# Three layers of attention and experts: the first sequence ahead of the weights' preparation, mixing in four column groups, a bank per step in the last turn, and new order tables

### Which function is being tuned?

```python
# L0_attn: 16 heads of 64, causal softmax over keys        -> out
# L0_ffn : x + attention(layernorm, 3-tap causal conv, rotated q and k, 16 heads of 8)
#          x + experts (4, one chosen per row, Dff 512)
# L1_attn: 16 heads of 8, blockwise softmax whose blend is not the exact softmax:
def step(carry, jkv):
    m, l, o = carry
    ...
    l_new = l * jnp.exp(m - m_new) + p.sum(-1)
    ob = jnp.einsum('bqk,bkd->bqd', p, v_j)
    o = o + (ob - o) * (l / l_new)[..., None]
...
# L1_ffn : 4-bit rounding of activations and weights in blocks of 16 (quant_dequant), gate, up, down:
def fp4_linear(x, w):
    xq = fp4_quant_dequant(x)
    wq = fp4_quant_dequant(w)
    return jnp.einsum('bsk,nk->bsn', xq, wq)
```

### Which lines change?

1. Seven loads (`first`) stand ahead; the first turn runs on them alone. The other weight loads are issued behind the first input load, and `prepare` runs on each engine between the first and the second turn. GpSimd clears the two stacks instead of VectorE.
2. `mix1` uses four column groups of 32 with 128 columns each, instead of two with 256. The columns of the projection weights are loaded in a matching order, and VectorE's masking step covers 128 partitions by 128 elements.
3. In the last turn (`alone`) layer 1's steps take a bank each (`bank_b`) and drop the waits for the shared bank.
4. The order tables of the four engines are new; a step of VectorE's `shift1` moves into `running_max1`.

```diff
+def bank_b(alone, step, n=0):
+
+    if not alone:
+        return 7
+    return dict(keys1=7, queries1=6, values1=5, scores1=n, probs_T1=n, mix1=4 + n, project1=6,
+                gate1=n, up1=4 + n, transpose_hq=n)[step]
...
 ORDERS = dict(
     pe=[
-        ("kq", 0), ("divide", 0), ("kq", 1), ("divide", 1), ("scores", 0, 0), ("scores", 0, 1),
-        ("project_v",), ("divide", 2), ("v", 0), ("divide", 3), ("scores", 0, 2), ("join",), ("scores", 0, 3),
...
-        ("scores1", 0), ("row_max", 3), ("row_max", 4), ("scores1", 1), ("row_max", 5), ("row_max", 6),
...
+        ("kq", 0), ("divide", 0), ("kq", 1), ("divide", 1), ("scores", 0, 0), ("v", 0), ("divide", 2),
+        ("scores", 0, 1), ("divide", 3), ("scores", 0, 2), ("join",), ("scores", 0, 3), ("project_y",), ("kq",
...
+        ("row_max", 4), ("row_max", 5), ("scores", 3, 0), ("scores1", 0), ("scores1", 1), ("row_max", 6),
...
-        def pipeline(eng, run):
+        def pipeline(eng, run, prepare):
 
 
             run(None, None, (0, 0), None)
+            prepare()
+            prep_over(eng)
             run(None, (0, 0), (0, 1), None)
...
+            first = [
+                (ident[:, :], consts[:, K_ID:K_ID + P]),
+                (ln1[:, 0:1], col(w["L0_ffn_ln1_w"])), (ln1[:, 1:2], col(w["L0_ffn_ln1_b"])),
+                (convw[:, :], w["L0_ffn_conv_w"].rearrange("c a k -> c (a k)")),
+                (wqkraw, w["L0_ffn_attn_w"][:, 0:2 * C]),
+                (tab[:, :], consts[:, K_BLK:K_END]),
+                (wbv[:, :], w["L0_ffn_attn_w"][:, 2 * C:3 * C]),
+            ]
...
                 if nn is not None:
                     load_x()
+                if i is None and nxt is None and prv is None:
+                    load_rest()
+                    sp.wait_ge(stacks_cleared, 3)
...
-            prep_over(pool)
-            pipeline(pool, run)
+            nc.gpsimd.memset(kst[:, :, :].bitcast(I32), 0).then_inc(stacks_cleared, 1)
+            nc.gpsimd.memset(qst[:, :, :].bitcast(I32), 0).then_inc(stacks_cleared, 1)
+            pool.wait_ge(stacks_cleared, 2)
+            nc.gpsimd.memset(kst[SHIFT_ROW:P, :, :], 1.0).then_inc(stacks_cleared, 1)
+            pipeline(pool, run, lambda: None)
...
+            def prepare():
+                pe.wait_ge(rope_read, 6)
+                pe.wait_ge(weights_loaded, 16 * PREP_LOADS)
+                pe.wait_ge(prep_dve, 4)
...
+            pe.wait_ge(first_loaded, 16 * FIRST_LOADS)
+            pe.wait_ge(prep_dve, FIRST_DVE)
...
-                    else:
+                    elif not alone:
                         pe.wait_ge(s1_ready, count(prv, BEHIND["s1_ready"], p))
-                    mm(ps[:, 7, :], qbd[:, 2 * p:2 * p + 2, :].rearrange("c h q -> c (h q)"), k1T,
+                    b = bank_b(alone, "scores1", p)
+                    mm(ps[:, b, :], qbd[:, 2 * p:2 * p + 2, :].rearrange("c h q -> c (h q)"), k1T,
                        start=True, stop=False)
...
                     for kt in range(NT):
-                        for g in (2 * half, 2 * half + 1):
-                            ins = mm(ps[32 * g:32 * g + 32, 7, 0:T // 2], v1[:, kt, 32 * g:32 * g + 32],
-                                     pT[:, kt, T // 2 * (g % 2):T // 2 * (g % 2 + 1)],
+                        for k in range(4):
+                            c0 = (DA - VCOLS) * half + VCOLS * k
+                            ins = mm(ps[32 * k:32 * k + 32, bank_b(alone, "mix1", half), 0:P], v1[:, kt, c0:c0 + 32], pT[:, kt, tile(k)],
                                      start=(kt == 0), stop=(kt == NT - 1))
                     ins.then_inc(o1_psum, 1)
...
                 def gate1(t):
                     if t == 0:
                         pe.wait_ge(xqT_ready, count(prv, BEHIND["xqT_ready"], 1))
+                    elif alone:
+                        pass
                     elif t == 1:
                         pe.wait_ge(hf_done, count(prv, BEHIND["hf_done"], 1))
```

More of the change, by code:

```diff
@@ L112 @@
 )
-PREP_LOADS = 28
+FIRST_LOADS = 7
+PREP_LOADS = 22
 BLEND_STEPS = 37
@@ L165 @@
[L165 to L179, removed]
@@ new lines @@
+        ("probs_T1", 1, 3), ("row_max", 38), ("row_max", 39), ("scores", 7, 2), ("row_max", 40), ("scores", 7,
+        3), ("z", 6), ("row_max", 41), ("row_max", 42), ("mix1", 1), ("row_max", 43), ("z", 7), ("project1",),
+        ("shift_rows",), ("sort",), ("ao",), ("transpose_xq",), ("exps", 0), ("exps", 1), ("gate", 0),
+        ("value", 0), ("exps", 2), ("gate1", 0), ("exps", 3), ("gate", 1), ("exps", 4), ("exps", 5), ("value",
+        1), ("exps", 6), ("up1", 0), ("transpose1",), ("exps", 7), ("down", 0), ("gate", 2), ("exps", 8),
@@ new lines @@
+        ("attend", 0, 0), ("attend", 0, 1), ("exps", 9), ("exps", 10), ("value", 2), ("gate1", 1), ("exps",
+        11), ("attend", 0, 2), ("attend", 0, 3), ("down", 1), ("exps", 12), ("exps", 13), ("project", 0),
+        ("gate", 3), ("up1", 1), ("value", 3), ("exps", 14), ("exps", 15), ("down", 2), ("exps", 16), ("exps",
+        17), ("gate", 4), ("exps", 18), ("exps", 19), ("attend", 1, 0), ("attend", 1, 1), ("exps", 20),
+        ("transpose_hq", 0), ("exps", 21), ("value", 4), ("gate1", 2), ("exps", 22), ("attend", 1, 2),
@@ new lines @@
+        ("attend", 1, 3), ("down", 3), ("exps", 23), ("exps", 24), ("up1", 2), ("project", 1), ("gate", 5),
+        ("value", 5), ("down", 4), ("exps", 25), ("exps", 26), ("transpose_hq", 1), ("gate", 6), ("exps", 27),
+        ("exps", 28), ("gate1", 3), ("value", 6), ("exps", 29), ("attend", 2, 0), ("attend", 2, 1), ("exps",
+        30), ("up1", 3), ("exps", 31), ("down", 5), ("exps", 32), ("down", 6), ("exps", 33), ("attend", 2, 2),
+        ("exps", 34), ("transpose_hq", 2), ("exps", 35), ("attend", 2, 3), ("exps", 36), ("exps", 37),
@@ L187 @@
[L187 to L196, removed]
@@ L202 @@
[L202 to L206, removed]
@@ L207 @@
-        ("value", 4), ("up1", 2), ("round_h", 2, 0), ("gate", 5), ("project", 1), ("round_h", 2, 1),
+        ("scores", 1, 0), ("scores", 1, 1), ("norm", 0), ("ln3_root",), ("ln3_apply",), ("ln2_stats",),
+        ("scores", 1, 2), ("scores", 1, 3), ("route",), ("norm", 1), ("scores", 2, 0), ("place",), ("scores",
+        2, 1), ("scores", 2, 2), ("ln2_root",), ("ln2_apply",), ("scores", 2, 3), ("row_max", 0), ("row_max",
+        1), ("row_max", 2), ("row_max", 3), ("values1",), ("norm", 2), ("row_max", 4), ("row_max", 5),
@@ new lines @@
+        ("row_max", 6), ("row_max", 7), ("row_max", 8), ("row_max", 9), ("scores", 3, 0), ("scores", 3, 1),
+        ("block_max1", 0), ("row_max", 10), ("row_max", 11), ("block_max1", 1), ("running_max1",), ("row_max",
+        12), ("row_max", 13), ("row_max", 14), ("row_max", 15), ("scores", 3, 2), ("sum1", 0), ("row_max",
+        16), ("sum1", 1), ("sum1", 2), ("row_max", 17), ("sum1", 3), ("scores", 3, 3), ("row_max", 18),
+        ("row_max", 19), ("norm", 3), ("scores", 4, 0), ("row_max", 20), ("ratios1",), ("scores", 4, 1),
@@ new lines @@
+        ("scores", 4, 2), ("row_max", 21), ("row_max", 22), ("scores", 4, 3), ("row_max", 23), ("row_max",
+        24), ("row_max", 25), ("row_max", 26), ("scores", 5, 0), ("row_max", 27), ("norm", 4), ("row_max",
+        28), ("scores", 5, 1), ("scores", 5, 2), ("row_max", 29), ("row_max", 30), ("scores", 5, 3),
+        ("row_max", 31), ("row_max", 32), ("row_max", 33), ("norm", 5), ("scores", 6, 0), ("mix1", 0),
+        ("scores", 6, 1), ("scores", 6, 2), ("row_max", 34), ("row_max", 35), ("scores", 6, 3), ("row_max",
@@ new lines @@
+        36), ("row_max", 37), ("scores", 7, 0), ("norm", 6), ("scores", 7, 1), ("row_max", 38), ("row_max",
+        39), ("scores", 7, 2), ("scores", 7, 3), ("row_max", 40), ("norm", 7), ("row_max", 41), ("row_max",
+        42), ("mix1", 1), ("row_max", 43), ("project1",), ("round_x", 0), ("round_x", 1), ("round_x", 2),
+        ("shift_rows",), ("ln0_stats",), ("ln0_root",), ("add_ao",), ("ln0_apply",), ("ln1_apply",), ("gate",
+        0), ("value", 0), ("gate", 1), ("up1", 0), ("value", 1), ("round_h", 0, 0), ("round_h", 0, 1),
@@ L208 @@
+        ("round_h", 0, 2), ("gate", 2), ("conv",), ("value", 2), ("project", 0), ("gate", 3), ("up1", 1),
+        ("value", 3), ("round_h", 1, 0), ("round_h", 1, 1), ("gate", 4), ("round_h", 1, 2), ("split", 0),
+        ("value", 4), ("up1", 2), ("round_h", 2, 0), ("gate", 5), ("round_h", 2, 1), ("project", 1),
         ("round_h", 2, 2), ("value", 5), ("gate", 6), ("value", 6), ("up1", 3), ("round_h", 3, 0), ("round_h",
-        3, 1), ("round_h", 3, 2), ("down1",), ("split", 1),
+        3, 1), ("round_h", 3, 2), ("split", 1), ("down1",),
@@ new lines @@
+        3), ("scores", 7, 2), ("scores", 7, 3), ("z", 6), ("z", 7), ("sort",), ("exps", 0), ("transpose_xq",),
+        ("exps", 1), ("gate", 0), ("exps", 2), ("exps", 3), ("gate1", 0), ("exps", 4), ("gate", 1), ("exps",
+        5), ("exps", 6), ("transpose1",), ("down", 0), ("exps", 7), ("exps", 8), ("gate", 2), ("exps", 9),
```

(158 more changed lines are left out.)

179 lines of the change are left out of this document (66 added, 113 removed), and 16 rows, old and new, of the table act.

### Where does the old version spend its time?

One profiled execution on the slowest core, in us unless ns is written; L12 is line 12 of the kernel. 1 busy time (PEld: TensorE's weight loads), 2 busy tenths in 40 slices (PEclk: granted clock), 3 DMA queues, 4 the chain that ended last, 5 costly groups with the idle time before them and its releaser, 6 DMA issues.

```text
span 3221.7 us, 53363 instructions
## 1 busy us (share of the span) xinstructions
PE 2813.9 (87%) x18319; PEld 1676.4 (52%) x18319; DVE 2254.1 (70%) x7719; ACT 1671.0 (52%) x4140; POOL 865.2 (27%) x1140
## 2 busy tenths in 40 slices
PE   1699899998979899898999989898999989898854
PEld 1146465564746456464655647464554646465532
DVE  5666776878677587767768786776868687765532
ACT  1255555555545455455555555455555555555521
POOL 0010222324232232322223242322323232222333
PEclk6699999999989999898999999899999999999965
DMA  3141403031230404114030312304031231401100
GB/s 76 22 88 38 90 31 74 28 75 56 51 80 31 78 24 71 60 45 87 31 81 21 79 52 52 80 31 100 12 69 52 57 75 38 90 31 31 42 31 3
DMA packets 127986, 174.34 MB, mean 54 GB/s; under 512 B 12962, under 2 KB 109028, under 8 KB 127716
## 3 DMA queue, kind: packets, MB, share of 16 engines
q1 hardware_dynamic: 109028, 155.19, 21.3%
q0 software_dynamic: 4096, 8.40, 0.9%
q10 hardware_dynamic: 14592, 7.34, 0.8%
HBM read 111.98 MB, written 16.19 MB: 40 GB/s over the span
## 4 chain that ended last, share of the span: by engine, by line
PE 58%; DVE 19%; DMA 7%; ACT 6%; SPq 6%; issue 2%; POOL 1%; POOLq 0%; DVEq 0%; ACTq 0%
PE ps L1593 7%; SPq L678 6%; PE ps L1608 5%; DMA out<-xn 5%; PE ps L1741 5%; PE ps L1821 5%; DVE ps L1032 4%; PE ps L1720 4%; PE ps L1646 3%; PE ps L1702 3%; PE ps L1628 3%; PE ps L1639 3%; PE ps L1570 3%; PE ps L1583 2%; PE ps L1837 2%
## 5 line engine op out<-in xcount | busy, mean ns | idle before, releaser
L1032 DVE CUSTOM_DVE_ANT_0 ps<-ps,causal_b 128x384 f32<-128x384 f32 (+3 forms) x2048 | 951.1, 518 | 241.7 <-PE ps L1702 147.1
L887 ACT ACTIVATE share_a<-ps,nma 128x128 f32<-128x128 f32 (+3 forms) x1024 | 530.4, 527 | 271.0 <-DVE nma L1032 266.7
L948 ACT ACTIVATE share_z<-ps 128x512 f32<-128x512 f32 (+1 forms) x704 | 374.3, 563 | 393.8 <-PE ps L1722 289.4
L732 POOL TENSOR_TENSOR vn<-va,rla 128x512 f32<-128x512 f32 x128 | 133.9, 1046 | 1014.4 <-DVE rla L1187 1014.0
L1702 PE MATMUL ps<-kst,qst 96*128 96x128 bf16 (+3 forms) x1024 | 247.6, 331 | 94.2 <-DVE nmx L1032 48.3
L1608 PE MATMUL ps<-share_a,vn 128*64 128x512 f32 (+3 forms) x2048 | 311.4, 447 | 0.2 <-POOL vn L732 0.2
L1720 PE MATMUL ps<-qst,kst 99*128 99x512 bf16 (+3 forms) x1024 | 258.2, 303 | 15.1 <-ACT share_z L948 10.8
L808 POOL TENSOR_TENSOR share_s<-share_s 128x352 f32<-128x352 f32 (+1 forms) x80 | 80.0, 1000 | 684.8 <-DVE share_s L1092 684.8
L1570 PE MATMUL ps<-xnTd,wkqT 128*128 128x512 f32 x512 | 249.2, 609 | 0.0
L1593 PE MATMUL ps<-share_g 64*128 64x128 f32 (+3 forms) x1024 | 206.2, 487 | 44.8 <-ACT share_a L887 40.5
L1608 PEld LDWEIGHTS ps<-share_a,vn 128*64 128x64 f32 x2048 | 137.5, 139 | 204.8 <-issue 157.3
(11 more groups left out here) (245 smaller groups left out, 5509.9 us busy)
## 6 DMA issues: line engine op xcount, KB each, us to landing
wexp<-in_experts SPq DMA_DIRECT2D x112, 768.0 KB, 5.4
qst<-part SPq DMA_DIRECT2D x144, 128.0 KB
kst<-part SPq DMA_DIRECT2D x144, 128.0 KB
share_r<-h_sorted SPq DMA_DIRECT2D x16, 448.0 KB, 3.4
y_sorted<-share_a ACTq DMA_DIRECT2D x16, 448.0 KB, 3.0
xin<-in_L_attn_x SPq DMA_DIRECT2D x16, 256.0 KB, 8.5
xk<-xn SPq DMA_DIRECT2D x16, 256.0 KB, 16.4
xres<-in_L_attn_x SPq DMA_DIRECT2D x16, 256.0 KB, 13.4
```

The lines of the kernel that those rows point to most:

```text
L887: activation(pa[:, h % 4, OFF[t]:OFF[t] + P * (t + 1)], ps[:, b + k, 0:P * (t + 1)], ACT.Exp, bias=nma[:, h, t:t + 1], scale=-1.0, accum_o ...
L948: activation(pt[:, n % 2, h % 4:h % 4 + k, 0:wd], src, ACT.Exp, scale=SCALE_B)\
L1032: return v.tensor_tensor_reduce(out=at, in0=at, in1=causal_b[:, T - P * (t + 1):T], scale=-1.0, scalar=3e38, op0=ALU.add, op1=ALU.min, acc ...
```

### How fast was the old version?

| what | value |
|---|---|
| time, median of 3 runs (range) | 3219.84 us (3211.49 to 3224.7) |
| profiled execution: its own time / span of the trace | 3223.53 us / 3221.7 us |
| TensorE matmul busy | 2813.9 us, 87% |
| VectorE busy | 2254.1 us, 70% |
| ScalarE busy | 1671.0 us, 52% |
| GpSimd busy | 865.2 us, 27% |
| 900 to 2700 us: TensorE busy, granted clock | 1652.90 of 1800 us, 0.96 |
| 50 to 80 us: TensorE busy, granted clock | 5.86 of 30 us, 0.50 |
| 3100 to 3222 us: TensorE busy, granted clock | 55.18 of 122 us, 0.54 |

### Faster or slower?

The kernel now needs 2.9% less time.

The changed kernel took 3125.3 us (median of 4 runs, 3115.93 to 3136.64) against 3222.27 us for the kernel before in the same comparison (4 runs, 3211.49 to 3225.6). The ratio is 0.9706, 95% interval 0.9657 to 0.9755: 97 us less, where the prediction said 70 us less, 3150 us, range 3110 to 3190. The profiled execution took 3134.5 us, its span is 3132.7 us.

The account below looks back on a forecast made before the run. It took chains to bound the start and last turn, and TensorE, busy 92%, to pace the full turns. Start 30, last turn 22 and full turns 24 made 76 us; it kept 70, predicting 3150 us, range 3110 to 3190.

Parts of the forecast that it names:

- The start: Before layer 1's first row-max matmul: preparation moves under the stack transfers, input lands at 10 us against 40.3, about 30 us less.
- The last turn: Last turn, nothing to hide behind: score copies overlap, transposes and mixing shorten, closing products run ahead; together some 22 us less.
- Scores: Last turn's eight score steps: with a bank each, the 0.59 us copies overlap the 2.07 us matmul pairs, about 5 us less.
- Transposes and mixing: Transposes and mixing of the last turn: some 5 us less.
- The closing layer: Last turn's closing layer: gate and up products, 1.55 us each, run ahead; four tiles cost about 12 us less.
- the mixing: 15 full turns: four column groups save about 0.8 us a step, twice a turn, some 24 us if nothing else ends the turn.
- the order tables: New order tables: can add or take away as much as the 24 us mixing term; 70 us kept.
- The rival: 15 full turns: new orders make TensorE wait about 6 us more in each, ending near 3240 us; slower given 0.05.

### Why the prediction held as a whole, and where its terms were off

**The main cause.** The 97 us have four sources: the earlier start, the last turn without waits for one bank, the mixing in four column groups, and the order tables. Each was taken out or put in by itself. With the preparation of the weights ahead of the first sequence again, the changed kernel takes 3151.0 us, 25.7 more. With one bank in the last turn it takes 3155.8 us, 30.5 more. With two column groups in the mixing it takes 3143.8 us, 18.5 more. The new order tables alone, put into the kernel before, bring 3222.9 to 3201.9 us, 21.0 less. The four add up to 95.7 us of the 97 measured. That they come so close is in part luck: by the 95% intervals of the times, each of the first three is uncertain by some 20 us (an estimate). The traces, split at the same events, are firmer for the two ends: 28.9 us more up to the first sum of the third turn with the preparation first, and 30.6 us more in the last stretch with one bank. No single source is most of the 97 us; two of them, the start and the last turn, are chains at the ends of the program with little beside them, and they give more than half.

The prediction kept 70 us. The earlier start and the cheaper mixing came as it reasoned. The rest of the way to 97 us came from what it had not counted, TensorE's clock in the last turn and a gain from the tables, and the range was wide enough to hold it.

**The start: right in mechanism and nearly in size.** The prediction said that the first sequence waits for the preparation, and that 30 us go when it needn't. The first row-max matmul moved from 97.92 to 69.43 us, 28.5 us. The preparation of weights runs in the shadow of the stack transfers, as was said, and the loads in the same queue were through in time. The input landed at 8.5 us, sooner than the 10 us of the estimate, but one small VectorE operation then stood for 4.97 us (last section), and a table load of ScalarE (1.28 us at 21.05), once hidden in the preparation, came onto the chain. The prediction calls the row maxima those of layer 1's attention; they belong to layer 0's second attention, and nothing in its sum depends on that.

**The last turn: the term was too small, 22 us for 30 to 33, and made of the wrong parts.** From the traces of before and after: key, query and value products 1.7 us, scores 13.8, transposes and mixing 10.8, the closing layer 6.8, together 33.1. With the changed kernel's last turn put back on one bank, its last stretch grew by 30.6 us; the 2.2 us that it still gained on the kernel before are the mixing's.

- *Scores, said about 5 us.* The prediction took away the copies between the pairs and left each pair at 2.07 us. Eight such pairs and the last copy would take 8 x 2.07 + 0.59 = 17.15 us against 22.37 before: 5.2 us by overlap, as said. They took 8.54 us. The other 8.6 us go with TensorE's granted clock, which the step left out: 0.50 (1.2 GHz) over all eight pairs before, 1.00 (2.4 GHz) after. Granted clock in the stretch of the scores (third number from the end), kernel before, with TensorE busy 17.02 of 22.50 us in pieces with a copy between:

```profile
3101.40:3123.90 22.50, 17.02 (x24) 5.21 (x24) 2.31 (x2) 4.69 (x8) 0.00 (x0) 0.50 0.00 0
```

  and the changed kernel, the products ahead of the scores and then the scores:

```profile
3038.50:3042.70 4.20, 4.17 (x12) 2.89 (x12) 0.00 (x0) 0.89 (x2) 1.08 (x1) 0.50 0.00 0
3043.60:3052.30 8.70, 7.92 (x24) 3.19 (x24) 2.29 (x1) 4.68 (x8) 0.00 (x0) 1.00 0.00 0
```

  Here TensorE ran key, query and value products without a gap (4.17 of 4.20 us), waited 0.92 us for GpSimd, and had the full clock from the first score pair on. With the short waits put back ahead of the scores alone, the first pair took 2.08 us and the fourth 0.94, in a row of pairs without gaps. In both kernels work without gaps came before the rise. The Trainium skill says on the page "TensorE: Matmul & The Clock Gate", section "What's actually happening", that "the default state is throttled, and activity releases the throttle"; these stretches agree.
- *Transposes and mixing, said some 5 us.* They went from 21.1 to 10.4 us. The same two causes act: no copy between them, and a higher clock (0.78 from 3079 to 3090 us, against 0.60 from 3150 to 3172 before). How much each gives wasn't separated. The four column groups add a third: with them and one bank the stretch took 19.0 us, 2.1 less than before.
- *The closing layer, said about 12 us.* It gave 6.8 (40.4 to 33.6 us). The step that failed is that gate and up products would run ahead: they have banks of their own, but the third pair stands behind the first tile's transposes in TensorE's order and the fourth behind the second's, and an engine walks its order. So the fourth pair (L1899) starts right behind the second tile's transposes (L1916) in the changed kernel (start us, us, what):

```profile
3113.14 0.90 PE ps L1916 x3
3114.05 1.17 PE ps L1899 x2
```

  With all four pairs put ahead of the transposes the closing layer took 30.9 us, 2.7 of the 5.2 us that were missing, and then VectorE's 4.22 us per tile set the pace.

**The full turns: the mixing was sized well, the order tables were not.** The prediction gave the mixing 24 us in 15 turns, 0.8 us a step. TensorE's time in it fell by 25.2 us over the 15 passes that run beside other work (57.6 to 32.4 us; 14 of them, 23.5 us, lie in the stretch of the full turns), and the step went from 1.85 to 1.01 us. The price taken from other products of the same widths, two times less for four column groups than for two, carried over. Some 20 us of it are seen in the length: the full turns took 2714.2 to 2729.9 us in five traces with four groups (mean 2720.3) and 2735.6 and 2746.0 in two traces with two groups and the new tables (mean 2740.8). With such a spread it can't be said whether the remainder was lost.

For the order tables the prediction said that they can add or take away as much as the mixing, named no mechanism, and lowered its sum from 76 to 70 us. Put into the kernel before alone, they made it 21 us faster (95% interval 13 to 26). In one trace each of before and of the tables alone, 7.8 us of that lie in the full turns; with the second trace that has the tables and two groups, the mean is 13 us. Where the rest lies isn't settled: the kernel before has one trace, and the five traces with four groups differ by 15.7 us in that stretch. What the tables did is seen in TensorE's waits, each in one trace of before and of the tables alone: less for layer 1's norm (26.9 to 9.9 us) and for the row maxima (43.4 to 31.9), more for ScalarE's exponentials and copies, and a wait that hardly was there: for the stacks' transfers, 4.2 us before and 10.8 to 26.9 in seven traces with the new tables.

**The rival** was that the new orders cost 6 us in each full turn, 3240 us in all. Alone they gained, so the sign was the other.

### What carries over to other kernels?

In a chain of small matmuls that nothing else fills, a wait between them can cost more than its own length: here, with the gaps gone, TensorE came to twice the clock, and that gave 8.6 us in the score pairs where the overlap itself gave 5.2. A bank of its own for each step frees the data, not the engine's order: look at what stands ahead of a step in its engine's list before counting on its running ahead. Price a new packing of matmuls by rows of the same kernel that already use it, as 82 ns against 152 did here.

### What did the runs show of the hardware?

A VectorE operation of 128 x 4 elements took 4.97 us on the chain of the start. VectorE's and GpSimd's own instructions around it, changed kernel (start us, us, engine, line, operation, out<-in, what):

```profile
7.77 7.02 POOL L856 MEMSET kst<- 32x8192 bf16 x1
...
9.65 0.16 DVE L1072 TENSOR_TENSOR mv<-st 128x4 f32<-128x4 f32 x1
9.84 4.97 DVE L1073 TENSOR_SCALAR mv<-mv 128x4 f32<-128x4 f32 x1
...
14.87 0.16 DVE L1076 SCALAR_TENSOR_TENSOR ve<-mv 128x4 f32<-128x4 f32 x1
```

It ended at 14.81 us, and GpSimd's clearing of the stack at 14.79. With the preparation first, when GpSimd has long been done, the same operation took 0.171 us. The operations of the norm just before it, with two inputs, ran beside the clearing in 0.16 us. In the kernel with the preparation first, VectorE's copies met the clearing instead: two of 128 x 128 elements, the first started at 7.81 us just behind GpSimd's instruction at 7.77, took 7.02 us together. In the changed kernel they started at 7.46 us, ahead of it, and took 0.46 us. The Trainium skill states this on the page "SBUF — State Buffer", section "Who interferes with whom": VectorE's `tensor_scalar` can enter a mode that takes a port pair shared with GpSimd, and whoever issues first holds it for the whole instruction; an operation with two inputs waits for GpSimd's reads, not for its writes. The traces agree with both. Moving the clearing from VectorE to GpSimd thus cost the start some 4.8 us (an estimate, 4.97 less 0.17); a kernel without that clearing on the chain's way wasn't tried, so neither the cost nor the port as its cause is shown by a run of its own.
